# One-core decoder layer: batch 1's ranks, x1 and q moved to earlier steps, and batch 0's output projection moved ahead of the last set's maxima

## The chip, the cores and the metric

The kernel runs on one core of one Trainium2 chip. The metric is the device time of one execution in microseconds; lower is better. The time before is the median of 3 runs, 122.27 us (121.88 to 122.44).

## The reference, cut to what matters

Two sequences (batches 0 and 1) of 256 rows of width 128 go through a decoder layer.

```
x1 = layernorm(x + where(rank(x @ router) < 128, x[flipped], 0))
x2 = layernorm(x1 + crossattention(x1, ctx))      # 16 heads of width 8, 512 context rows
y  = layernorm(x2 + shared_expert(x2) + sum over 8 experts, the best 2 by sigmoid score)
```

The attention inside the first block is overwritten by the flipped rows, so only the selection of the 128 rows with the highest router score (the "rank") remains of it. q, k, v and the output projection of the cross attention have biases.

## The kernel before, in words

TensorE (PE), VectorE (DVE), ScalarE (ACT) and GpSimd (POOL) each have one program written out by hand, tied together by semaphores. Each engine works its program strictly in order.

**Opening.** Batch 0's router scores are dotted on DVE, spread over a tile by ACT (`spread_weights`), transposed on PE (`spread_rows`, L961), and counted on DVE (`rank_rows`, L671, with two instructions of L677). PE also projects k and v of both batches. From x1 of batch 0 comes `q_first` (L996) and from it the first band of q; `k_select_into` (L942, a "high" and a "low" matmul of 512 columns) makes the first band of k.

**Attention steps n = 0 to 31.** Four heads form a set `g`; batch 0 has sets 0 to 3 and batch 1 sets 4 to 7. In step n PE issues `scores(n)` (L1024) into one of two `ring` banks, and DVE takes the negated row maxima of it (L875, 128x1024). `scores(n)` for n >= 2 waits for the maxima of step n-2. Every fourth step has the set's maxima complete. POOL then splits them in two parts (`max_parts`, L356 and L357, waiting for `maxima` >= 4(g+1)), PE adds them to q in `max_rows(g)` (L1067, L1070) in step 4g+5, and ACT copies the result (`q_max_of`, L504). From step 6 on PE also issues the transposed scores (`scores_t`, L1058) of a unit, ACT their exponentials (L513), and PE the products with v (`p_v`, L1082) eight steps later.

**Side work.** The table `SIDE` says which selections are issued in which step: `("k0", s)` and `("k1", s)` are k bands of batch 0 and 1, `("q0", s)` q bands of batch 0, `("x1T", 1)` the transposes of batch 1's x1, `("q1", 0)` its q projection (L981), `("q1s", i)` its q bands in pairs. Side work, transposed scores and maxima share three `e_bank` banks in turn (`take_slot` waits until ACT, or the engine named, has emptied the item three before). `keep_busy` (L927) issues matmuls of ones whose result nobody reads: 2 of them in each of the steps 6, 7 and 8 (`FILLED`), and one ahead of each `k0`/`k1` item in a step after 3.

**Batch 1's x1.** Its ranks are counted by DVE after the maxima of step 3. POOL's program goes on with them only behind the first set's maxima:

```
for g in range(B * SETS):
    max_parts(g)
    if g == 0:
        residual_1()            # L324, L326, L329; signals residual_ready
        power(1, TT)            # L310, waits for DVE's var_eps
        ...                     # x1 of batch 1, L376, two instructions
```

DVE waits for `residual_ready` after the maxima of step 5, and then computes the statistics (L628, L633, L635) before it goes on to the maxima of step 6.

**The chain of a batch.** `CHAIN` is the way from the attention's output to the expert layer: transposes of the output (`oT`), division on DVE, `hT`, the bias on DVE (`ht`, L773), the output projection `attn_out` (L1119), the residual and statistics on DVE, x2 (L641), its transposes (`x2T`, L1128) and the router. For batch 0 they are issued in steps 31, 32, 33, 35 and 37, each at the end of its step. In step 33 `max_rows(7)` is issued before `attn_out(0)`. From step 36 on PE issues the expert layer (L1156, L1173), nine feed-forward units per batch.

Of the kernel before, what the change touches and what calls it, by code (L numbers as in the profile page):

```python
# [16 lines left out]
TT, SC, IC = T // P, S // P, INNER // P  # L17
# [18 lines left out]
E_BANKS = 3  # L36
# [8 lines left out]
def max_step(g):  # L45
    return 4 * g + 5


def unit_of(n):
# [4 lines left out]

SIDE = {0: (("k0", 1),), 1: (("k0", 2),), 2: (("k0", 3), ("q0", 1)), 3: (("k1", 0), ("q0", 2)),
        4: (("k1", 1), ("k1", 2)), 5: (("k1", 3),), 8: (("q0", 3),), 9: (("x1T", 1),), 10: (("q1", 0),), 14: (("q1s", 0),),
        18: (("q1s", 1),)}

FILLED = (6, 7, 8)

# [5 lines left out]
def e_ring():  # L68

    slots = []  # L70
    for n in range(FIRST_EXPERT):
        if unit_of(n) is not None:
            slots += [("half", unit_of(n), 0), ("half", unit_of(n), 1)]
        slots += SIDE.get(n, ())
        slots += [("max", g) for g in range(B * SETS) if max_step(g) == n]
        slots += [(kind, 0) for kind, at in zip(CHAIN, CHAIN_AT[0]) if at == n]
    return slots


# [11 lines left out]
def decoder_layer(nc, x_rows, x_flip, row_router, ctx_t, wq_bq, wk_bk, wv, wo_wr, bv_bo_br, w_gate, w_up, w_down, out):  # L91
    ctx = ExitStack()
    with ctx:
# [97 lines left out]

        k_bank = (ring[1][:, 0, :], ring[1][:, 1, :])
        v_bank, k_sel_bank = (ring[0][:, 0, :], o_bank[:, :]), ring[0][:, 1, :]
        rank_bank = (e_bank[0], o_bank)
        x1T_bank, q_first, q_bank = e_bank[2], e_bank[0][:, 0:T], e_bank[1][:, 0:T]

        g_bank, u_bank = (ring[0][:, 0, :], ring[1][:, 0, :]), (ring[0][:, 1, :], ring[1][:, 1, :])
# [80 lines left out]
        def _(pool):  # L278
# [90 lines left out]
# [3 lines that stand above are left out]
                    residual_1()  # L372
                    power(1, TT).then_inc(rstd_ready, 1)
                    pool.wait_ge(rstd_ready, 1)
                    for t in range(TT, 2 * TT):
                        last = nc.gpsimd.tensor_scalar(x1[:, t, :], pre_ln[:, t, :], moments[:, t, 0:1], rstd[:, t:t + 1],  # L376
                                                       ALU.subtract, ALU.mult)
                    last.then_inc(x1_ready, 1)
                if g == 1:
                    residual_2()  # L380
                if g == 2:
                    split_q(1)
                    link(nc.gpsimd.memset(earlier8[:, :, :, :], 1.0))
                    nc.gpsimd.affine_select(out=earlier8[:, :, :, :], in_=earlier8[:, :, :, :], compare_op=ALU.is_gt, fill=0.0,
                                            base=0, pattern=[[0, TT], [1, EXPERTS], [-1, EXPERTS]],
                                            channel_multiplier=0).then_inc(earlier8_ready, 1)
                for i in range(done, min(2 * FFNS, done + (0, 3, 3, 3, 3, 3, 3, 0)[g])):
                    split_weights(i)
                    done = i + 1
# [19 lines left out]
        def _(act):  # L409
# [40 lines left out]
            def k_band_of(s):  # L450
                act.wait_ge(k_sel_full, s + 1)
                band_of(0, s, k_sel_bank).then_inc(k_band_ready, 1)
# [117 lines left out]
            q_first_hi()  # L570
            act.wait_ge(one_rows_ready, 1)
            k_band_of(0)
            v_of(1)
            copy_q(0)
            for n in range(FIRST_EXPERT):
                if n in (17, 25, 33):
                    copy_o((n - 17) // 8)
                if unit_of(n) is not None:
                    exps(unit_of(n))
                if n == 0:  # L580
                    spread_weights(1)
                for item in SIDE.get(n, ()):
                    if item[0] == "x1T":
                        copy_x1t(1)
                    elif item[0] == "q1":
                        copy_q(1)
                    else:
                        empty(item)
                if n == 37:
                    tanh_of(0)  # L590
                for g in range(B * SETS):
                    if n == max_step(g):
                        q_max_of(g)
# [20 lines left out]
        def _(dve):  # L614
# [56 lines left out]
            def rank_rows(b):  # L671
                lo = TT * b
                if b == 0:
                    dve.wait_ge(later_ready, 1)
                dve.wait_ge(rw_rows, b + 1)
                for t in range(TT):
                    last = nc.vector.scalar_tensor_tensor(out=junk[:, t, :], in0=rank_bank[b][:, 0:T],  # L677
                                                          scalar=rw[:, lo + t:lo + t + 1], in1=later[:, t, :], op0=ALU.subtract,
                                                          op1=ALU.is_gt, accum_out=rank[:, lo + t:lo + t + 1])
                last.then_inc(rank_done, 1)  # L680
# [191 lines left out]
            for n in range(STEPS_ATT):  # L872
                g, t, jp = n // 4, n // 2 % 2, n % 2
                dve.wait_ge(scores_full, n + 1)
                nc.vector.tensor_reduce(neg_max[:, g, t, 2 * jp:2 * jp + 2], ring[n % 2][:, :, :], AX.X,  # L875
                                        ALU.max, negate=True).then_inc(maxima, 1)
                if n == 3:
                    rank_rows(1)
                if n == 5:
                    dve.wait_ge(residual_ready, 1)  # L880
                    statistics_of(pre_ln, TT)
                    variance_of(TT)
# [40 lines left out]
        def _(pe):  # L923
# [11 lines left out]
            def high(sel, s):  # L935
                return sel[:, 4 * I_OF[s]:4 * I_OF[s] + 4, :, :].rearrange("p h n k -> p (h n k)")
# [24 lines left out]
            def spread_rows(b):  # L961
                if b == 0:
                    pe.wait_ge(ident_ready, 1)
                pe.wait_ge(rw_ready, b + 1)
                for t in range(TT):
                    last = nc.tensor.transpose(rank_bank[b][:, P * t:P * t + P], rw_wide[:, TT * b + t, :], ident[:, :])
                last.then_inc(rw_rows, 1)

            def x1_transposed_into(dst, b):
                pe.wait_ge(x1_ready, b + 1)  # L970
# [4 lines left out]
            def q_proj_into(dst, b):  # L975
# [3 lines left out]
                else:  # L979
# [2 lines left out]

            pe.wait_ge(ones_ready, 1)
            keep_busy(e_bank[2], 14)
            spread_rows(0)
            k_proj(0)
            k_proj(1)
            v_proj(0, range(SC))
# [2 lines left out]
            pe.wait_ge(rank_done, 1)  # L991
            nc.tensor.matmul(q_first, bq_band[:, :, :, :].rearrange("p h n k -> p (h n k)"), all_one[:, :], start=True, stop=False)
            x1_transposed_into(x1T_bank, 0).then_inc(x1T_full, 1)
            v_proj(1, range(1))
            pe.wait_ge(x1t_ready, 1)
            nc.tensor.matmul(q_first, wq_band[:, :, :, :].rearrange("p h n k -> p (h n k)"), x1t[:, 0, :], start=False,  # L996
                             stop=True).then_inc(q_full, 1)
            pe.wait_ge(sel_ready, 3)
            k_select_into(k_sel_bank, 0, 0).then_inc(k_sel_full, 1)
            q_proj_into(q_bank, 0).then_inc(q_full, 1)  # L1000
            v_proj(1, range(1, SC))

            def scores(n):
                dst = ring[n % 2]
# [23 lines left out]
            def take_slot(item):  # L1028

                i = SLOT_OF[item]  # L1030
                if i == 0:
                    pe.wait_ge(x1t_ready, 1)
                elif i == 1:
                    pe.wait_ge(q_band_ready, 1)
                elif i == 2:
                    pe.wait_ge(q_sb_ready, 1)
                else:
                    kind = SLOTS[i - E_BANKS][0]
                    if kind in BY_ACT:
                        pe.wait_ge(slot_act, taken_by_act(SLOTS[i - E_BANKS]))  # L1040
                    else:
                        freed, times = {"oT": (h_ready, 1), "hT": (ht_ready, 1), "attn": (attn_ready, 1),
                                        "x2T": (x2t_ready, 1), "router": (logits_ready, 1)}[kind]
                        pe.wait_ge(freed, times)
                return slot_bank(item)
# [75 lines left out]

            def x2_transposed(b):
                dst, full = chain_dst("x2T", b)
                if b == 1:
                    pe.wait_ge(attn_ready, 2)
                pe.wait_ge(x2_ready, b + 1)
                for t in range(TT):
                    last = nc.tensor.transpose(dst[:, P * t:P * t + P], x2[:, TT * b + t, :], ident[:, :])  # L1128
                last.then_inc(full, 1)
# [49 lines left out]
            def side(n, item):  # L1179
                kind, i = item  # L1180
                dst = take_slot(item)
                if kind in ("k0", "k1"):
                    if n > 3:
                        keep_busy(dst, 1)
                    last = k_select_into(dst[:, :], int(kind == "k1"), i)
# [12 lines left out]
            for n in range(STEPS):  # L1198
# [3 lines left out]
                    scores_t(unit_of(n))  # L1202
                for item in SIDE.get(n, ()):
                    side(n, item)
                if n == 2:

                    pe.wait_ge(v_ready, 2)
                    spread_rows(1)
                for g in range(B * SETS):
                    if n == max_step(g):  # L1210
                        max_rows(g)
                if n in FILLED:
                    if n == FILLED[0]:

                        pe.wait_ge(rank_done, 2)
                    keep_busy(o_bank, 2)
                if n == FIRST_EXPERT - 1:
                    for part in EARLY_UP[n]:
# [5 lines left out]
                    p_v(v // 2 - 1, 1)  # L1224
                if n < FIRST_EXPERT:
                    for kind, at in zip(chain, CHAIN_AT[0]):
                        if n == at:
                            kind(0)
                if n in EARLY_UP and n < FIRST_EXPERT - 1:
                    for part in EARLY_UP[n]:  # L1230
# [49 lines left out]
```

## Time and profile before

| | |
|---|---|
| runs before | 122.27 us (121.88 to 122.44, 3 runs) |
| the profiled execution | 122.03 us, its span 120.3 us |
| mean granted TensorE clock | 0.993 |
| PE busy | 112.2 us, 93% of the span |
| DVE, ACT, POOL busy | 91.8, 73.6, 51.3 us |
| maxima of all steps (L875) | 32 of 1.22 us, 38.2 us |

The page gives the share that each engine is busy. The chain of waits leads back from the last instruction; the timeline says in which order an engine did its work, what it waited for and how long. The profiled execution's own time is 1.73 us above its span.

### The profile page before, as it was taken

What the parts mean: (1) busy time and instruction counts of PE and PEld (TensorE: products, weight loads), DVE (VectorE), ACT (ScalarE), POOL (GpSimd) and SP (SyncE); (2) the same over time, 40 slices, a digit from 0 to 9 for tenths busy, and PEclk for the clock granted to TensorE, in tenths of its full rate; (3) what the DMA queues carried; (4) which work ended last, traced back from release to release, by engine and by line L of the source; (5) the groups of instructions that cost most, each with busy time, mean ns of one, the idle gap of its engine ahead of it and who ended that gap; (6) DMA issues with size and microseconds to landing.
All of it is one profiled execution on the core that took longest, in us unless ns stands there. A gap on an engine that the chain in (4) does not pass through costs nothing.

```text
span 120.3 us, 2679 instructions
## 1 busy us (share of the span) xinstructions
PE 112.2 (93%) x976; PEld 85.4 (71%) x976; DVE 91.8 (76%) x194; ACT 73.6 (61%) x161; POOL 51.3 (43%) x105
## 2 busy tenths in 40 slices
PE   5998999899999999999997999999999999999920
PEld 5956756685555654655563577999999999999920
DVE  6499599987888788998825357975996799965672
ACT  0865786586988978988767573445465524645200
POOL 7852033489798948659302000222434204422211
PEclk9999999999999999999999999999999999999997
DMA  1846998000000000000000000000000000100001
GB/s 38 240 159 245 195 424 367 0 0 0 3 8 0 0 0 5 0 0 5 0 0 0 5 0 0 0 0 5 0 0 0 3 0 8 44 0 0 5 0 44
DMA packets 2877, 5.43 MB, mean 45 GB/s; under 512 B 432, under 2 KB 2224, under 8 KB 2480
## 3 DMA queue, kind: packets, MB, share of 16 engines
q1 hardware_dynamic: 2000, 4.40, 11.0%
q10 hardware_dynamic: 864, 0.85, 2.2%
q8 instruction: 8, 0.13, 0.5%
q14 instruction: 5, 0.04, 0.1%
HBM read 4.99 MB, written 0.26 MB: 44 GB/s over the span
## 4 chain that ended last, share of the span: by engine, by line
PE 79%; DVE 5%; issue 5%; DMA 4%; POOL 2%; ACT 1%; POOLq 1%; SPq 0%; DVEq 0%
PE ring L1156 21%; PE o_bank L1082 14%; PE e_bank L1173 11%; PE ring L1024 9%; PE e_bank L1058 7%; DMA flip_sb<-x_flip_dram 4%; PE e_bank L944 2%; PE e_bank L1067 2%; PE o_bank L927 1%; PE e_bank L945 1%; PE e_bank L949 1%; PE e_bank L1070 1%; PE e_bank L1119 1%; PE e_bank L981 1%; PE e_bank L927 1%
## 5 line engine op out<-in xcount | busy, mean ns | idle before, releaser
L875 DVE TENSOR_REDUCE neg_max<-ring 128x2 f32<-128x1024 f32 x32 | 38.2, 1222 | 5.9 <-PE ring L1024 5.7
L513 ACT ACTIVATE probs<-e_bank 128x512 f32<-128x512 f32 x64 | 34.3, 596 | 9.1 <-PE e_bank L1058 8.5
L406 POOL TENSOR_TENSOR x<-x,scaled 128x256 f32<-128x256 f32 x14 | 10.4, 744 | 30.0 <-ACT scaled L557 17.8
L1082 PE MATMUL o_bank<-probs,v_aug 128*32 128x256 f32 x256 | 20.2, 391 | 0.0
L1058 PE MATMUL e_bank<-q_max,k_band 32*128 32x256 f32 x128 | 18.8, 325 | 0.3 <-ACT q_max L504 0.3
L1173 PE MATMUL e_bank<-wd_sb,ctx_sb 128*128 128x128 f32 x140 | 18.3, 274 | 0.0
L1173 PEld LDWEIGHTS e_bank<-wd_sb,ctx_sb 128*128 128x128 f32 x140 | 17.0, 191 | 0.0
L1024 PE MATMUL ring<-k_band,q_band 32*128 32x512 f32 x64 | 16.0, 494 | 0.0
L817 DVE SCALAR_TENSOR_TENSOR silu<-tanh_sb,ring 128x512 f32<-128x512 f32 x18 | 12.3, 685 | 4.7 <-ACT tanh_sb L541 4.4
L825 DVE TENSOR_TENSOR ctx_sb<-ring,silu 128x512 f32<-128x512 f32 x18 | 12.4, 691 | 3.6 <-PE e_bank L1173 3.2
L557 ACT ACTIVATE scaled<-e_bank,weight 128x128 f32<-128x128 f32 x24 | 7.5, 366 | 11.8 <-PE e_bank L1173 11.8
L1058 PEld LDWEIGHTS e_bank<-q_max,k_band 32*128 32x128 f32 x128 | 12.5, 183 | 2.0 <-issue 0.9
L1024 PEld LDWEIGHTS ring<-k_band,q_band 32*128 32x128 f32 x64 | 5.9, 181 | 11.0 <-issue 8.7
L541 ACT ACTIVATE tanh_sb<-ring 128x512 f32<-128x512 f32 x18 | 10.8, 602 | 4.6 <-PE ring L1156 4.2
L1156 PE MATMUL ring<-x2t_hi,wg_hi 128*128 128x256 f32 x36 | 11.6, 323 | 0.0
L310 POOL TENSOR_TENSOR rstd<-var_eps,neg_half 128x2 f32<-128x2 f32 x5 | 3.6, 713 | 16.6 <-DVE var_eps L635 11.9
L1156 PE MATMUL ring<-x2t_hi,wu_hi 128*128 128x256 f32 x36 | 10.2, 282 | 0.0
L1156 PE MATMUL ring<-x2t_hi,wu_lo 128*128 128x256 f32 x36 | 10.1, 279 | 0.0
L1156 PE MATMUL ring<-x2t_lo,wu_hi 128*128 128x256 f32 x36 | 10.1, 279 | 0.0
L1156 PE MATMUL ring<-x2t_hi,wg_lo 128*128 128x256 f32 x36 | 10.0, 279 | 0.0
L1156 PE MATMUL ring<-x2t_lo,wg_hi 128*128 128x256 f32 x36 | 10.0, 279 | 0.0
L927 PE MATMUL e_bank<-all_one 128*128 128x128 f32 x34 | 7.0, 376 | 1.3 <-DVE all_one L646 1.3
(172 smaller groups left out, 202.3 us busy)
## 6 DMA issues: line engine op xcount, KB each, us to landing
wg_sb<-w_gate_dram SPq DMA_DIRECT2D x1, 1152.0 KB, 5.1
wu_sb<-w_up_dram SPq DMA_DIRECT2D x1, 1152.0 KB, 8.0
wd_sb<-w_down_dram SPq DMA_DIRECT2D x1, 1152.0 KB, 10.3
ctx_sb<-ctx_t_dram ACTq DMA_DIRECT2D x2, 256.0 KB, 5.6
flip_sb<-x_flip_dram SPq DMA_DIRECT2D x2, 128.0 KB, 5.3
x_sb<-x_rows_dram ACTq DMA_DIRECT2D x1, 128.0 KB, 4.4
x_sb<-x_rows_dram SPq DMA_DIRECT2D x1, 128.0 KB, 5.4
out_dram<-x SPq DMA_DIRECT2D x1, 128.0 KB, 1.8
```

Of the source, the lines that this page charges most:

```text
L406: nc.gpsimd.tensor_tensor(x2_b, x2_b, scaled[:, m % 2, :], ALU.add).then_inc(added, 1)
L513: nc.scalar.activation(probs[:, w % 3, 2 * jp + half, :, :], src[:, :].rearrange("p (c t) -> p c t", c=2), ACT.Exp, scale=SCALE).then_inc( ...
L541: nc.scalar.activation(tanh_sb[:, f % 2, :], g_bank[f % 2], ACT.Tanh, scale=0.5).then_inc(tanh_done, 1)
L817: nc.vector.scalar_tensor_tensor(out=silu2[:, f % 2, :], in0=tanh_sb[:, f % 2, :], scalar=1.0, in1=g_bank[f % 2], op0=ALU.add, op1=ALU.mul ...
L825: nc.vector.tensor_tensor(hidden[:, f % 2, :, :].rearrange("p c t -> p (c t)"), u_bank[f % 2], silu2[:, f % 2, :], ALU.mult).then_inc(hidd ...
L875: nc.vector.tensor_reduce(neg_max[:, g, t, 2 * jp:2 * jp + 2], ring[n % 2][:, :, :], AX.X, ALU.max, negate=True).then_inc(maxima, 1)
L927: nc.tensor.matmul(dst[:, 0:P], all_one[:, 0:P], all_one[:, 0:P], start=True, stop=True)
L1024: last = nc.tensor.matmul(dst[:, jj, :], q_band[band, b, s, P * t:P * t + P], k_band[band, b, s, :], start=True, stop=True, tile_position= ...
L1058: last = nc.tensor.matmul(dst[:, T * cc:T * cc + T], k_band[band, b, s, P * c:P * c + P], q_max[band, g % 2, :], start=True, stop=True, ti ...
L1082: last = nc.tensor.matmul(o_bank[32 * j:32 * j + 32, 0:T], v_aug[:, b, 2 * cp + cc, 4 * I_OF[s] + j, :], probs[:, w % 3, j, cc, :], start= ...
L1156: last = nc.tensor.matmul(dst[f % 2][:, T * c:T * c + T], w[:, e, P * c:P * c + P], x[:, b, :], start=(k == 0), stop=(k == 2))
L1173: last = nc.tensor.matmul(rows_of(f, t), hidden[:, f % 2, c, P * t:P * t + P], wd_sb[:, e, c, :], start=(c == 0), stop=(c == IC - 1))
```

## The change

The sides move: batch 1's ranks are a side item of step 1 (DVE counts them after the maxima of step 1), `k1` 0 to 2 move to steps 2 to 4, `q0` 1 and 2 to steps 3 and 4, `x1T` from step 9 to 6, `q1` from 10 to 7, and the `q1s` from 14 and 18 to 10 and 14. DVE waits for the residual and computes batch 1's statistics after the maxima of step 3 instead of step 5. ACT spreads batch 1's router scores before it copies v of batch 1. POOL splits batch 1's q behind the maxima of set 1 instead of set 2. In the opening the high part of the first k selection is issued before `q_first` and the low part behind it, and all of v of batch 1 is projected after q. In step 33 `attn_out(0)` is issued before `max_rows(7)`, with its bank ahead in the turn, and three `keep_busy` stand before the transposes of x2 of batch 0.

```diff
-SIDE = {0: (("k0", 1),), 1: (("k0", 2),), 2: (("k0", 3), ("q0", 1)), 3: (("k1", 0), ("q0", 2)),
-        4: (("k1", 1), ("k1", 2)), 5: (("k1", 3),), 8: (("q0", 3),), 9: (("x1T", 1),), 10: (("q1", 0),), 14: (("q1s", 0),),
-        18: (("q1s", 1),)}
+SIDE = {0: (("k0", 1),), 1: (("k0", 2), ("rank", 1)), 2: (("k0", 3), ("k1", 0)), 3: (("q0", 1), ("k1", 1)), 4: (("q0", 2), ("k1", 2)),
+        5: (("k1", 3),), 6: (("x1T", 1),), 7: (("q1", 0),), 8: (("q0", 3),), 10: (("q1s", 0),), 14: (("q1s", 1),)}
...
+        slots += [("attn", 0)] if n == CHAIN_AT[0][2] else []
         slots += [("max", g) for g in range(B * SETS) if max_step(g) == n]
-        slots += [(kind, 0) for kind, at in zip(CHAIN, CHAIN_AT[0]) if at == n]
+        slots += [(kind, 0) for kind, at in zip(CHAIN, CHAIN_AT[0]) if at == n and kind != "attn"]
...
                 if g == 1:
+                    split_q(1)
                     residual_2()
                 if g == 2:
-                    split_q(1)
...
             k_band_of(0)
+            spread_weights(1)
             v_of(1)
...
-                if n == 0:
-                    spread_weights(1)
...
+                if n == 1:
+                    rank_rows(1)
                 if n == 3:
-                    rank_rows(1)
-                if n == 5:
                     dve.wait_ge(residual_ready, 1)
                     statistics_of(pre_ln, TT)
                     variance_of(TT)
...
             x1_transposed_into(x1T_bank, 0).then_inc(x1T_full, 1)
-            v_proj(1, range(1))
+
+            pe.wait_ge(sel_ready, 3)
+            pe.wait_ge(k_hi_ready, 1)
+            nc.tensor.matmul(k_sel_bank, high(sel_k_hi, 0), k_hi[:, 0, :], start=True, stop=False)
             pe.wait_ge(x1t_ready, 1)
             nc.tensor.matmul(q_first, wq_band[:, :, :, :].rearrange("p h n k -> p (h n k)"), x1t[:, 0, :], start=False,
                              stop=True).then_inc(q_full, 1)
-            pe.wait_ge(sel_ready, 3)
-            k_select_into(k_sel_bank, 0, 0).then_inc(k_sel_full, 1)
+            pe.wait_ge(k_lo_ready, 1)
+            nc.tensor.matmul(k_sel_bank, low(0, 1), k_lo[:, 0, :], start=False, stop=True).then_inc(k_sel_full, 1)
             q_proj_into(q_bank, 0).then_inc(q_full, 1)
-            v_proj(1, range(1, SC))
+            v_proj(1, range(SC))
...
             def x2_transposed(b):
                 dst, full = chain_dst("x2T", b)
+                if b == 0:
+                    keep_busy(dst, 3)
...
-                if n == 2:
-
-                    pe.wait_ge(v_ready, 2)
-                    spread_rows(1)
+                if n == CHAIN_AT[0][2]:
+
+                    attn_out(0)
                 for g in range(B * SETS):
                     if n == max_step(g):
                         max_rows(g)
                 if n in FILLED:
                     if n == FILLED[0]:
 
-                        pe.wait_ge(rank_done, 2)
+                        pe.wait_ge(v_ready, 2)
                     keep_busy(o_bank, 2)
...
```

## Rows read from the trace of the kernel before

**Rows 1.** The page, busy time and share of the span of TensorE.

```profile
PE 112.2 (93%) x976; PEld 85.4 (71%) x976; DVE 91.8 (76%) x194; ACT 73.6 (61%) x161; POOL 51.3 (43%) x105
```

**Rows 2.** Windows of one set each: length, busy time of each engine, granted clock.

```profile
34.45:40.07 5.62, 5.62 (x66) 3.20 (x66) 4.66 (x5) 5.08 (x12) 5.15 (x12) 1.00 0.02 4
...
45.80:50.88 5.08, 5.08 (x62) 2.76 (x62) 4.75 (x5) 4.74 (x11) 3.63 (x9) 1.00 0.00 0
```

**Rows 3.** Timeline of DVE, steps 0 to 6: start, length, instructions, idle before.

```profile
14.37 3.49 DVE L875 TENSOR_REDUCE neg_max<-ring 128x2 f32<-128x1024 f32 x3 [1.11 <-PE ring L1024]
...
19.23 0.48 DVE L677 SCALAR_TENSOR_TENSOR junk<-o_bank,rw,later 128x256 f32<-128x256 f32 x1
...
20.04 2.59 DVE L875 TENSOR_REDUCE neg_max<-ring 128x2 f32<-128x1024 f32 x2
22.55 0.48 DVE L628 BATCH_NORM_STATS2 stats<-pre_ln 128x6 f32<-128x128 f32 x2
...
23.34 0.17 DVE L635 TENSOR_SCALAR var_eps<-moments 128x2 f32<-128x2 f32 x1
23.42 1.22 DVE L875 TENSOR_REDUCE neg_max<-ring 128x2 f32<-128x1024 f32 x1
```

**Rows 4.** Timeline of POOL behind the first set's maxima.

```profile
19.39 0.20 POOL L356 CAST max_wide<-neg_max 128x8 fp32r<-128x8 f32 x1 [3.15 <-DVE neg_max L875]
19.67 0.21 POOL L357 TENSOR_TENSOR max_wide<-neg_max,max_wide 128x8 fp32r<-128x8 f32 x1
20.22 0.24 POOL L324 TENSOR_SCALAR kept<-rank 128x2 f32<-128x2 f32 x1 [0.34 <-DVE junk L677]
20.55 0.62 POOL L326 TENSOR_TENSOR pre_ln<-flip_sb,kept 128x256 f32<-128x256 f32 x1
21.24 0.73 POOL L329 TENSOR_TENSOR pre_ln<-pre_ln,x_sb 128x256 f32<-128x256 f32 x1
23.59 0.72 POOL L310 TENSOR_TENSOR rstd<-var_eps,neg_half 128x2 f32<-128x2 f32 x1 [1.62 <-DVE var_eps L635]
24.42 1.60 POOL L376 TENSOR_SCALAR x<-pre_ln,moments,rstd 128x128 f32<-128x128 f32 x2
```

**Rows 5.** Timeline of PE, steps 5 to 10.

```profile
22.47 0.50 PE L1024 MATMUL ring<-k_band,q_band 32*128 32x512 f32 x2
23.29 0.51 PE L1058 MATMUL e_bank<-q_max,k_band 32*128 32x256 f32 x4 [0.32 <-ACT q_max L504]
23.73 0.71 PE L927 MATMUL o_bank<-all_one 128*128 128x128 f32 x4
...
27.64 0.44 PE L972 MATMUL e_bank<-ident,x 128*128 128x128 f32 x2
...
29.31 0.70 PE L981 MATMUL e_bank<-x1t,wqb_sb 128*128 128x256 f32 x2
```

**Rows 6.** Chain that ended last, fillers of step 8 and batch 0's way: start, length.

```profile
26.84 0.44 PE o_bank L927 x4
...
60.47 0.50 DVE ht L773
61.01 0.38 PE e_bank L1067
...
62.13 0.66 PE e_bank L1119 x4
...
65.08 0.61 DVE x L641 x2
65.83 0.41 PE e_bank L1128 x2
```

**Rows 7.** Windows of PE at the end: length, busy, granted clock.

```profile
115.00:116.00 1.00, 0.16 (x2) 1.00 0.00 0
...
117.00:118.00 1.00, 0.00 (x0) 1.00 0.00 0
118.00:119.00 1.00, 0.00 (x0) 0.81 0.03 11
```

More of the change, by code:

```diff
@@ L193, in decoder_layer @@
         v_bank, k_sel_bank = (ring[0][:, 0, :], o_bank[:, :]), ring[0][:, 1, :]
-        rank_bank = (e_bank[0], o_bank)
+        rank_bank = (e_bank[0], e_bank[(SLOT_OF[("rank", 1)] + 2) % E_BANKS])
         x1T_bank, q_first, q_bank = e_bank[2], e_bank[0][:, 0:T], e_bank[1][:, 0:T]
@@ L579, in _ @@
                     exps(unit_of(n))
-                if n == 0:
-                    spread_weights(1)
                 for item in SIDE.get(n, ()):
+                    if item[0] == "rank":
+                        continue
                     if item[0] == "x1T":
@@ L674, in rank_rows @@
                     dve.wait_ge(later_ready, 1)
-                dve.wait_ge(rw_rows, b + 1)
+                if b == 0:
+                    dve.wait_ge(rw_rows, 1)
+                else:
+                    dve.wait_ge(slot_full, SLOT_OF[("rank", 1)] + 1)
                 for t in range(TT):
@@ L966, in spread_rows @@
                     last = nc.tensor.transpose(rank_bank[b][:, P * t:P * t + P], rw_wide[:, TT * b + t, :], ident[:, :])
-                last.then_inc(rw_rows, 1)
+                return last
             def x1_transposed_into(dst, b):
@@ L984, in _ @@
             keep_busy(e_bank[2], 14)
-            spread_rows(0)
+            spread_rows(0).then_inc(rw_rows, 1)
             k_proj(0)
@@ L1041, in take_slot @@
                     else:
-                        freed, times = {"oT": (h_ready, 1), "hT": (ht_ready, 1), "attn": (attn_ready, 1),
+                        freed, times = {"rank": (rank_done, 2), "oT": (h_ready, 1), "hT": (ht_ready, 1), "attn": (attn_ready, 1),
                                         "x2T": (x2t_ready, 1), "router": (logits_ready, 1)}[kind]
@@ L1123, in x2_transposed @@
                 dst, full = chain_dst("x2T", b)
+                if b == 0:
+                    keep_busy(dst, 3)
                 if b == 1:
@@ L1181, in side @@
                 dst = take_slot(item)
-                if kind in ("k0", "k1"):
+                if kind == "rank":
+                    last = spread_rows(1)
+                elif kind in ("k0", "k1"):
                     if n > 3:
@@ L1226, in _ @@
                     for kind, at in zip(chain, CHAIN_AT[0]):
-                        if n == at:
+                        if n == at and kind is not attn_out:
                             kind(0)
```

## The prediction

> **What bounds the kernel now.** I began with the page: TensorE is busy for 112.2 of 120.3 us [rows 1]. The next view is the windows, cut where one set of four steps ends and the next begins: PE is busy for the whole of each, 5.08 of 5.08 us in a plain set and 5.62 of 5.62 in a set that also carries a pair of batch 1's q bands, while DVE has 4.75 and ACT 4.74 [rows 2]. So from the first exponentials on, PE's instruction stream sets the pace, with DVE only 0.33 us per set behind it. What counts in such a stretch is how much work PE has (a move within it changes nothing) and every moment in which PE stands idle (it comes back nowhere). Last come the timelines of the stretch that the change rearranges: steps 0 to 6 on DVE [rows 3], POOL behind the first set's maxima [rows 4] and PE [rows 5], then the chain of waits around batch 0's x2 [rows 6]. The reader is to see who waits for whom around 19 to 25 us. In the stretch up to step 5 DVE hardly rests: three maxima in 3.49 us (1.16 each), the ranks in 0.81 (19.23 to 20.04), two maxima in 2.59, the statistics in 0.87 (22.55 to 23.42).
>
> **The opening.** The high part of the k selection takes the place of v's first chunk in the gap while ACT copies x1, and v's chunk goes behind q. PE issues the same matmuls up to the first scores, so I cost it at nothing: k's band gets ready a little earlier, but the first scores stand behind the v chunks on PE in both kernels. The same holds for ACT's spreading of the router scores ahead of v; the work that hides it is the first maxima on DVE. Its bounds are, as an estimate from the lengths of two small matmuls (0.44 [rows 5]), half of that gained and all of it lost; both go in the range.
>
> **Steps 0 to 5 on PE.** The sides are dealt out anew, but the list up to step 6 is the same, less one filler (only two k items are left in steps after 3), 0.22 us by half of what a pair costs in its cheaper form (0.44 [rows 6]). PE had come to the scores of step 6 at 22.47 without a wait [rows 5]; now it gets there at about 22.25. The rank transposes are two of the smallest matmuls, moved by one step.
>
> **DVE and POOL, the step that matters.** DVE's maxima 0 to 3 and the ranks, now between 1 and 2, need 4 x 1.16 + 0.81 us: from 14.37 they end at 19.82 [rows 3]. Then DVE waits for batch 1's residual. But POOL's program still has the residual *behind* `max_parts(0)`, which waits for all four maxima of set 0, so POOL starts on it only when DVE has reached its wait. That the ranks are ready two maxima earlier doesn't help. From the end of the maxima POOL's chain is [rows 4]: 0.16 to the first cast, 0.28 to the second part, 0.18 to `kept` (no wait for the ranks now, but the op before has to be done), 0.33 to the product, 0.69 to the sum, 0.73 for it. Together 2.37 us: the residual is ready at 22.19. Before, this chain ran while DVE had the ranks and two more maxima to do, and DVE waited for hardly anything; the cover is moved away, and DVE stands for 2.4 us. Queued behind that wait on DVE are the statistics (0.87) and the maxima of step 4. Statistics from 22.24, maxima 4 from 23.11 to 24.27, maxima 5 to 25.43.
>
> **Who waits for DVE.** PE can issue the scores of steps 4 and 5 meanwhile, the sides and `max_rows(0)`, but the scores of step 6 want maxima 4, and everything else of PE is queued behind them. PE stands from 22.3 to 24.3: 2.0 us idle. Next comes `x1T`, now in step 6. Batch 1's x1 follows the statistics: 0.79 to `var_eps`, 0.25 to the power, 0.83 to x1, 1.60 for it [rows 3, 4], so it is ready at 25.71. PE is through with the scores (0.43 of the 0.50 shown, as the next starts before their end) and the transposed scores (0.44, from 23.29 to 23.73) at 25.17 and waits another 0.6 us. After that, 0.44 for the transposes and 0.44 for the fillers (it is 0.64 of the 0.71 shown after narrow matmuls, 0.44 after full-width ones [rows 5, 6]), so that the scores of step 7 start at about 26.6 instead of 24.4. What is won back: the 0.32 us that PE waited for ACT's q_max copy in step 6 [rows 5], as the copy now is done long before, and the filler, 0.22. `x1T` (0.44 [rows 5]) and `q1` (0.63 of the 0.70 shown) only change their step, as do the two pairs of q bands (5.62 against 5.08, some 0.54 each [rows 2]); PE issues them in either case and was saturated in the steps that they leave. In idle time: 2.0 + 0.6 - 0.32 - 0.22 = 2.06 us, rounded to 2.1. POOL's split of batch 1's q now stands in set 1, a cast and a subtraction of 256 elements, 1.35 us by the nearest rows of that size (0.62 and 0.73 [rows 4]). Behind it on POOL stand additions that nobody needs before step 33, weight splits, and the parts of set 2. It costs between nothing and some tenths there, and I take nothing, as it is work moved by one set.
>
> **Step 33 and the fillers.** Batch 0's bias is done on DVE at 60.97, and the projection started at 62.13 because `max_rows(7)` and a `p_v` stood before it [rows 6]. Now it starts at 61.0, and x2 comes 1.1 us earlier, at 64.6. PE used to stand for the 0.81 us between 65.02 and 65.83. But the three fillers are issued before the wait, whether it is needed or not: 3 x 0.22, plus up to 0.2 for the change from narrow tiles, 0.66 to 0.86. The transposes take 0.41 after an idle and may take 0.22 in a stream. So 1.22 us (0.81 + 0.41) become 0.88 to 1.27; a gain of 0.34 to a loss of 0.05, I take 0.15 gained. The last q_max copy is 0.66 later, hidden because the transposed scores that read it are issued two steps later.
>
> **Sum.** 122.03 + 2.1 - 0.15 = 123.98 us for the profiled execution. The median shown is 0.24 above that execution, so by it 124.2; I give 124.1.
>
> **Where one row and a rule meet: the clock.** PE's last matmul ends at 115.16, the granted clock is still 1.00 in the window of 117 to 118, and falls in that of 118 to 119 [rows 7]: an engine idle for over 2.8 us had kept its 2.4 GHz. The new idle is 2.0 us, so the sum takes no loss of clock. The Trainium skill (TensorE: Matmul & The Clock Gate, "A second HAM failure mode: psum-queue depth-cycling") says that short idles which come often between groups of matmuls can also drop the engine to half its rate, and this is the shape of 2.0 us idle, 0.9 of work, 0.6 idle. By that rule the result is rival A; no row here shows it.
>
> **Rival A, the clock falls between 22 and 26 us.** Against it stand the last rows [rows 7]. If PE has 1.2 GHz from step 6 through step 8, where it has some 4.5 us of work (22.47 to step 9's transposes at 27.64, less the wait and the scores ahead of them [rows 5]), up to 4.5 us are added, half of it more likely, as parts of the steps are waits: 125.5 to 128.5.
>
> **Rival B, the stall is absorbed.** If PE ran ahead enough, or the sets after it had slack that nobody shows, DVE's stall would be made up by 32 steps. DVE has 0.33 us per set in hand, so it could catch up 2 us in six sets, but PE, with 5.08 of 5.08, can't [rows 2]. It needs hidden waits inside PE's "busy". That would give 121.9 to 123.
>
> **Rival C, faster.** The mechanism is the same wait, short: if POOL delivered the residual within about 0.4 us of maxima 3, PE's arrival 0.22 earlier, the q_max wait of 0.32 filled by x1T and the 0.15 at x2 would remain, 0.7 in all: 121.3 to 121.6. It decides at a wait of DVE of about 1 us, and by POOL's order it is 2.4. The early projection is its other half: were the fillers fully hidden, 0.8 rather than 0.15 would be won there.
>
> **Chances.** The forecast, a DVE wait of 1.8 to 2.8 us that passes to the end: 0.73, in itself 123.3 to 125.0. Rival A 0.13, B 0.08, C 0.06. The range has to leave out at most 2 in 10: it takes the forecast and the edges of A and B, 123.0 to 125.8. A difference under 0.5% (0.6 us) can't be told from no change. Slower by more than that: the forecast, A and a little of B, 0.88. Same: most of B, 0.06. Faster: C and the rest, 0.06.
>
> **What would show it.** In the changed kernel's timeline DVE should wait for POOL's L329 after maxima 3, for some 2.4 us, where nothing like it stood before; PE should be idle for 2 us before the scores of step 6, released by DVE's maxima, and for 0.6 us before `x1T`, released by POOL's x1. A plain set should still take 5.08 us. The projection should start right after `ht`, and PE's 0.81 us wait before x2's transposes should be gone, with three fillers in its place. The prediction is wrong if POOL's residual runs before `max_parts(0)` ends, if the sets become shorter, or if the granted clock falls below 1.00 around 25 us.

## The result, and the profile after

The changed kernel takes 129.18 us (129.06 to 129.30, 4 runs) against 122.11 us: 1.0589 times the time before, 95% interval 1.0569 to 1.0609. I had forecast 124.1 us in a range of 123.0 to 125.8. The side was right and the size was not: 7.1 us were lost, not the 1.95 of the sum. The clock also falls by itself in a few executions of the kernel before (8 of 51, at 126.3 to 128.0 us), and the ratios below leave such executions out on both sides.

The wait that was forecast is there. Timeline of DVE in the changed kernel (start, length, instructions, idle before and its releaser):

```profile
17.34 2.35 DVE L879 TENSOR_REDUCE neg_max<-ring 128x2 f32<-128x1024 f32 x2
22.00 0.49 DVE L629 BATCH_NORM_STATS2 stats<-pre_ln 128x6 f32<-128x128 f32 x2 [2.31 <-POOL pre_ln L329]
...
22.89 3.48 DVE L879 TENSOR_REDUCE neg_max<-ring 128x2 f32<-128x1024 f32 x3
```

DVE waits 2.31 us for POOL's L329 behind maxima 3, where it had worked on without such a wait [rows 3]. POOL does the same operations as in [rows 4]. Its residual (L329) comes no earlier, at 21.24 in both; only x1 (L376) comes 0.54 us earlier, at 23.88, as the statistics do:

```profile
19.76 0.20 POOL L356 CAST max_wide<-neg_max 128x8 fp32r<-128x8 f32 x1 [3.62 <-DVE neg_max L879]
...
21.24 0.73 POOL L329 TENSOR_TENSOR pre_ln<-pre_ln,x_sb 128x256 f32<-128x256 f32 x1
...
23.88 1.59 POOL L376 TENSOR_SCALAR x<-pre_ln,moments,rstd 128x128 f32<-128x128 f32 x2
```

PE behind it, from the scores of step 6 to those of step 8:

```profile
24.16 0.50 PE L1031 MATMUL ring<-k_band,q_band 32*128 32x512 f32 x2 [1.76 <-DVE neg_max L879]
24.50 0.40 PE L1065 MATMUL e_bank<-q_max,k_band 32*128 32x256 f32 x4
25.62 0.66 PE L976 MATMUL e_bank<-ident,x 128*128 128x128 f32 x2 [0.73 <-ACT probs L513]
26.07 1.06 PE L931 MATMUL o_bank<-all_one 128*128 128x128 f32 x4
27.06 0.79 PE L1031 MATMUL ring<-k_band,q_band 32*128 32x512 f32 x2
...
30.22 0.79 PE L1031 MATMUL ring<-k_band,q_band 32*128 32x512 f32 x2
```

Two idle stretches, 1.76 and 0.73 us. The second is put down to an exponential, but the code doesn't have `x1T` wait for it: it waits for x1, whose last instruction on POOL ends at 23.88 + 1.59 = 25.47, in the same moment. Then comes what the sum did not have: the scores take 0.79 instead of 0.50 us [rows 5], the fillers 1.06 instead of 0.71. The windows of PE (length, busy, granted clock) show why:

```profile
24.00:25.00 1.00, 0.73 (x6) 1.00 0.00 0
25.00:26.00 1.00, 0.38 (x2) 0.72 0.00 0
26.00:27.00 1.00, 1.00 (x6) 0.50 0.07 16
34.00:38.00 4.00, 4.00 (x29) 0.50 0.01 2
38.00:39.00 1.00, 1.00 (x14) 0.50 0.00 0
39.00:40.00 1.00, 1.00 (x17) 0.95 0.00 0
```

The granted clock is 1.00 (2.4 GHz) up to 25 us, 0.72 on average from 25 to 26 and 0.50 (1.2 GHz) after that, so it falls at about 25.4 us, and it is back at about 39.1: 13.7 us at the lower level, though PE is recorded busy for all of it from 25.62 us on. Afterwards a plain set takes the time that it had, 5.05 of 5.05 us against 5.08 [rows 2]:

```profile
47.15:52.20 5.05, 5.05 (x63) 2.74 (x59) 4.72 (x5) 4.67 (x10) 3.61 (x9) 1.00 0.00 0
```

### The profile page after: what moved, and what is told of

Read it like the earlier page. It is cut to its first block, busy times and chain, and to the rows that moved or that the text cites. A ratio compares the mean times of both kernels' runs of the same rounds, so it can differ in the third digit from the quotient of the medians.

```text
span 127.6 us, 2687 instructions
## 1 busy us (share of the span) xinstructions
PE 117.4 (92%) x980; PEld 88.9 (70%) x980; DVE 92.0 (72%) x194; ACT 74.1 (58%) x161; POOL 51.4 (40%) x105
## 4 chain that ended last, share of the span: by engine, by line
PE 75%; DVE 11%; issue 5%; DMA 3%; POOL 2%; ACT 1%; POOLq 1%; DVEq 0%
PE ring L1165 20%; PE o_bank L1089 15%; PE e_bank L1182 10%; PE ring L1031 8%; PE e_bank L1065 7%; DVE neg_max L879 5%; DMA x_sb<-x_rows_dram 3%; PE o_bank L931 2%; PE e_bank L1074 2%; DVE junk L681 1%; PE e_bank L953 1%; PE e_bank L985 1%; PE e_bank L1077 1%; PE e_bank L1126 1%; PE e_bank L976 1%
## 5 line engine op out<-in xcount | busy, mean ns | idle before, releaser
L1089 PE MATMUL o_bank<-probs,v_aug 128*32 128x256 f32 x256 | 21.1, 406 | 0.0
L1065 PE MATMUL e_bank<-q_max,k_band 32*128 32x256 f32 x128 | 19.7, 342 | 0.0
L1031 PE MATMUL ring<-k_band,q_band 32*128 32x512 f32 x64 | 17.4, 540 | 1.8 <-DVE neg_max L879 1.8
L1031 PEld LDWEIGHTS ring<-k_band,q_band 32*128 32x128 f32 x64 | 6.4, 197 | 14.3 <-issue 9.8
L1065 PEld LDWEIGHTS e_bank<-q_max,k_band 32*128 32x128 f32 x128 | 13.6, 200 | 1.8 <-issue 0.9
L1165 PE MATMUL ring<-x2t_hi,wu_hi 128*128 128x256 f32 x36 | 10.2, 283 | 0.0
L356 POOL CAST max_wide<-neg_max 128x8 fp32r<-128x8 f32 x8 | 1.6, 198 | 17.1 <-DVE neg_max L879 17.1
## 6 DMA issues: line engine op xcount, KB each, us to landing
flip_sb<-x_flip_dram SPq DMA_DIRECT2D x2, 128.0 KB, 5.2
x_sb<-x_rows_dram ACTq DMA_DIRECT2D x1, 128.0 KB, 4.1
x_sb<-x_rows_dram SPq DMA_DIRECT2D x1, 128.0 KB, 5.2
out_dram<-x SPq DMA_DIRECT2D x1, 128.0 KB, 1.8
```

The source lines that it names most:

```text
L1031: last = nc.tensor.matmul(dst[:, jj, :], q_band[band, b, s, P * t:P * t + P], k_band[band, b, s, :], start=True, stop=True, tile_position= ...
L1065: last = nc.tensor.matmul(dst[:, T * cc:T * cc + T], k_band[band, b, s, P * c:P * c + P], q_max[band, g % 2, :], start=True, stop=True, ti ...
L1089: last = nc.tensor.matmul(o_bank[32 * j:32 * j + 32, 0:T], v_aug[:, b, 2 * cp + cc, 4 * I_OF[s] + j, :], probs[:, w % 3, j, cc, :], start= ...
L1165: last = nc.tensor.matmul(dst[f % 2][:, T * c:T * c + T], w[:, e, P * c:P * c + P], x[:, b, :], start=(k == 0), stop=(k == 2))
```

## The experiments

**The residual ahead of the first set's maxima.** In the changed kernel POOL's `residual_1()` moves out of the loop:

```diff
+            residual_1()
             for g in range(B * SETS):
                 max_parts(g)
                 if g == 0:
-                    residual_1()
```

> The changed kernel with one edit: POOL does batch 1's residual before it waits for the first set's maxima. Theory S (the whole loss is DVE's wait for the residual and what it starts, PE's idle time and the fall of the granted clock): the ranks end at 17.4 us, the residual takes 1.8 us from there, so it is ready by 19.3, before maxima 3 end at 19.7; DVE's wait of 2.3 us goes, PE is not idle before the scores of step 6, the granted clock stays 1.00 around 25 us, and the time falls below the kernel before, to 121.2 to 122.0 us. Rival P (the moved sides of steps 2 to 8 cost PE time or the clock by themselves): the granted clock still falls around 25 us and the time stays above 124 us.

Measured: 121.65 us (12 runs), ratio 0.997 (0.9955 to 0.9986). DVE and POOL in its timeline:

```profile
18.45 0.73 POOL L329 TENSOR_TENSOR pre_ln<-pre_ln,x_sb 128x256 f32<-128x256 f32 x1
...
19.53 0.48 DVE L629 BATCH_NORM_STATS2 stats<-pre_ln 128x6 f32<-128x128 f32 x2
```

The residual is ready at 19.18, the statistics follow maxima 3 with no wait, the clock is 1.00 in every window from 18 to 42 us. One moved call takes back all of the 7 us and 0.4 more. Theory S holds: with the wait gone, the moved sides by themselves cost nothing that these runs could show.

**The idle time filled, the wait left in.** The fillers go in, and PE's wait for `v_ready` moves with them from step 6 to step 5.

```diff
+                if n == 5:
+                    pe.wait_ge(v_ready, 2)
+                    keep_busy(o_bank, 7)
                 if n in FILLED:
-                    if n == FILLED[0]:
-
-                        pe.wait_ge(v_ready, 2)
                     keep_busy(o_bank, 2)
...
                 elif kind == "x1T":
+                    keep_busy(dst, 2)
                     last = x1_transposed_into(dst, 1)
```

> The changed kernel with 7 fillers (matmuls of ones) on PE in step 5, in front of the wait for the scores of step 6, and 2 in front of the transposes of batch 1's x1. DVE's wait stays as it is. Theory C (PE's idle time itself is worth 2 us, as predicted, and the other 5 us are the granted clock): the clock stays 1.00, DVE still waits 2.3 us, and the time is 123.9 to 124.5 us. Rival D (the clock is only a sign, the waits behind it cost the time): the time stays above 127 us.

Measured: 123.34 us (6 runs), ratio 1.0114 (1.0092 to 1.0137). Its timelines have the wait and the fillers, and its mean granted clock is 1.00:

```profile
21.86 0.49 DVE L629 BATCH_NORM_STATS2 stats<-pre_ln 128x6 f32<-128x128 f32 x2 [2.31 <-POOL pre_ln L329]
...
22.10 1.78 PE L931 MATMUL o_bank<-all_one 128*128 128x128 f32 x14
24.02 0.50 PE L1031 MATMUL ring<-k_band,q_band 32*128 32x512 f32 x2
```

The scores of step 6 come at 24.02 and came at 24.16, so no useful work is more than some 0.2 us earlier up to there, and yet most of the loss is gone: 1.0589 less 1.0114 is 0.0475 of the time before, or 5.8 us, and that is the clock's share. The timelines give the same: from the scores of step 6 to those of step 12 it is 15.56 us in the changed kernel (24.16 to 39.72) and 9.66 us here (24.02 to 33.68), 5.9 us less. Theory C holds, though 0.6 us below its range. The wait itself costs 1.0114 less 0.997, or 1.8 us.

**Only the second stretch filled** (2 fillers before `x1T`, the 7 left out).

> The changed kernel with 2 fillers in front of the transposes of batch 1's x1 only; the first idle stretch of 1.76 us stays. If the first stretch alone brings the clock down: as the changed kernel, 128 to 129.5 us. If it takes both idle stretches together: the clock stays 1.00 and the time is about 124 us.

Measured: 128.94 to 138.89 us in 4 runs, none near 124. In its trace the first stretch is 1.73 us long, the second has gone, and the clock falls all the same:

```profile
24.05 0.50 PE L1031 MATMUL ring<-k_band,q_band 32*128 32x512 f32 x2 [1.73 <-DVE neg_max L879]
...
24.00:26.00 2.00, 1.95 (x14) 0.95 0.04 8
26.00:28.00 2.00, 2.00 (x10) 0.50 0.00 0
```

The first stretch is enough. PE had been at work again for over 1.5 us, from 24.05, when the clock fell.

**One part of the change alone in the kernel before**: the residual's wait and the statistics after maxima 3.

```diff
                 if n == 3:
                     rank_rows(1)
-                if n == 5:
                     dve.wait_ge(residual_ready, 1)
```

> The kernel before with one part of the change alone: DVE waits for the residual and computes the statistics after maxima 3 instead of 5; ranks, x1's transposes and all sides stay where they were. DVE should wait 1.9 us (from the end of the ranks at 20.04 to the residual at 21.97), and maxima 4 end at about 24.1, so that PE is idle for 1.6 us before the scores of step 6. Theory S, with the clock kept: 0.32 us of q_max wait comes back, 1.3 us slower than before, 123.4 us. If this stretch brings the clock down: 126 to 129 us.

Measured: 127.34, 127.37, 129.77 and 133.19 us. The two lowest give a ratio of 1.0433 (1.0401 to 1.0465); the other two, at a mean clock of 0.93 and 0.90, lost more, one of them beyond the range expected. In the profiled execution (127.34 us) DVE waits 1.87 us, PE 1.60, and the clock is low from about 25.5 to 35.8 us, by the averages of 0.76 and 0.56 in the two windows below:

```profile
21.80 0.48 DVE L628 BATCH_NORM_STATS2 stats<-pre_ln 128x6 f32<-128x128 f32 x2 [1.87 <-POOL pre_ln L329]
...
23.95 0.49 PE L1023 MATMUL ring<-k_band,q_band 32*128 32x512 f32 x2 [1.60 <-DVE neg_max L875]
...
25.00:26.00 1.00, 1.00 (x9) 0.75 (x8) 1.00 (x2) 0.80 (x2) 0.26 (x1) 0.76 0.00 0
34.00:36.00 2.00, 2.00 (x14) 0.56 (x15) 1.02 (x1) 1.40 (x3) 0.00 (x0) 0.56 0.00 0
```

So the wait and the statistics, moved forward by two steps in DVE's program, carry most of the loss. The low level lasts 10.2 us here and 13.7 us in the changed kernel; what ends it the runs don't show.

**Half of the first stretch filled** (3 fillers instead of 7, none before `x1T`).

> The changed kernel with 3 fillers in front of the scores of step 6, so that the first idle stretch shrinks from 1.76 us to about 1.1 us; the second of 0.7 us stays, and so does DVE's wait. If 1.1 us of idle is short enough: clock 1.00, about 123.3 us as with the idle time wholly filled. If not: 128 us or more, in some or all runs.

Measured: 123.28 us in one run at a mean clock of 0.995, 127.86 to 132.90 in the three others at 0.90 to 0.96. With idle stretches of 1.03 and 0.72 us (read in the run of 127.86) the clock held once in four. There is no safe length between 0.3 and 1.8 us that these runs would name.

**The part in step 33 alone, in the kernel before**, with its three fillers, and then without them.

```diff
+                if n == CHAIN_AT[0][2]:
+                    attn_out(0)
                 for g in range(B * SETS):
                     if n == max_step(g):
                         max_rows(g)
...
                 dst, full = chain_dst("x2T", b)
+                if b == 0:
+                    keep_busy(dst, 3)
```

> The kernel before with the part in step 33 alone: the output projection ahead of the last set's maxima, and three fillers before x2's transposes. Theory F (as predicted: the idle time of 0.81 us is won and the fillers put 0.78 us of PE work in its place): -0.15 us, so within 0.3 us of the kernel before. Rival E (the early projection is worth its 1.1 us on the chain): 0.7 us faster or more.

> The kernel before with the early output projection alone, without the three fillers before x2's transposes. Theory F (the fillers gave back most of what the early projection wins): 0.8 us faster than before, ratio about 0.9935, against 0.9973 with them. Rival: the fillers kept the clock up in the expert layer; then no faster than with them.

Measured: 0.9973 (0.9960 to 0.9987) with the fillers, 0.9931 (0.9913 to 0.9950) without, the clock 1.00 throughout in both profiles. PE at the end of step 35, first with and then without:

```profile
64.46 0.64 PE L1083 MATMUL o_bank<-probs,v_aug 128*32 128x256 f32 x8
65.03 0.94 PE L928 MATMUL e_bank<-all_one 128*128 128x128 f32 x6
65.80 0.38 PE L1131 MATMUL e_bank<-ident,x 128*128 128x128 f32 x2
```

```profile
64.30 0.64 PE L1083 MATMUL o_bank<-probs,v_aug 128*32 128x256 f32 x8
64.90 0.41 PE L1129 MATMUL e_bank<-ident,x 128*128 128x128 f32 x2
```

Without fillers x2's transposes follow the last `p_v` at once; with them 0.77 us of work nobody needs stands between. The early projection is worth 0.8 us and the fillers give back 0.5 of it. Theory F holds.

**The fillers of the change taken out of the repaired kernel, and then those of steps 6 to 8.** The repaired kernel is `residual_first`. First the three `keep_busy` before x2's transposes go, then also the two of each of the steps 6, 7 and 8; the third kernel has one in each of these steps.

> The kernel with the residual first, and the three fillers before batch 0's x2 transposes taken out. There x2 is ready at 64.45 us and PE is free at 64.61, so the fillers hide no wait; theory F: 0.6 to 0.75 us faster than with them, about 121.0 us (against 122.27 before), clock 1.00 throughout. Rival: PE gets a wait of its own there, or the clock falls; 121.5 us or more.

> As residual_first_no_x2_fillers, and the 2 fillers of each of the steps 6, 7 and 8 taken out as well (this leaves two single ones ahead of k items). PE issued 1.65 us of them in steps in which DVE waited for PE 0.85, 0.70 and 0.32 us. If the clock holds: up to 1.4 us faster than that kernel, 119.7 to 120.3. If the gaps in steps 6 to 8 that are opened bring the clock down, as 1.76 us of idle did: 124 us or more.

> As residual_first_no_x2_fillers, with 1 filler instead of 2 in each of the steps 6, 7 and 8. PE work falls by 3 x 0.22 us in steps in which DVE waits for PE: 0.5 to 0.7 us faster than that kernel (ratio to before about 0.988) if the clock holds in all runs; if it falls in some as it did without any filler, runs of 122 us and more among those of 120.7.

Measured: 0.9930 (0.9907 to 0.9953), 121.31 us, without those before x2; that is 0.4% below `residual_first`, less than the 0.6 to 0.75 us expected but of the kind. With none in steps 6 to 8 either, 11 runs spread from 120.70 to 133.21 us with a median of 122.98; none is in the 119.7 to 120.3 us expected if the clock held, nine took 122.02 us or more, and seven of these nine stayed below the 124 us expected of a fall. The profiled one (123.02 us) has the clock at 0.50 from 26.0 to 32.8 us, with only 0.31 us of recorded idle time before it from 20 us on. Here the fall costs less, with 6.8 us at the low level. With one per step, 0.9880 (0.9860 to 0.9901), 120.81 us: five runs of 120.49 to 121.01 and one of 124.79. This last kernel is the fastest here by its median; it may also be nearer to the edge, by that one run.

**The kernel before without the six fillers of steps 6 to 8.**

> The kernel before with the 2 fillers of each of the steps 6, 7 and 8 taken out; its side work of x1 and q stays in steps 9 and 10. If the fillers earned their place, the clock falls around 25 us and the time is 125 us or more; if they didn't, it is 0.3 to 1 us faster than before, as DVE is nearly as slow as PE there.

Measured: 122.56, 124.00, 127.78 and 127.88 us. Two of the four are below the 125 us expected. In the profile (124.00 us) PE is idle for 0.33 and 0.37 us before step 8's scores, and the clock is low from about 25.4 to 32.1 us. The fillers had earned their place: without them the kernel before loses its clock at the same place, around 25.4 us, that the change hollowed out.

## Why the prediction was wrong, point by point

- **The opening at nothing and the sides at one filler less (0.22 us): not contradicted.** The repaired kernel at 0.9970 and the step-33 part alone at 0.9973 leave 0.04 us for all of them, and each ratio is uncertain by about 0.2 us, so these runs can't tell 0.22 us from nothing. The 0.32 us of q_max wait is won only where DVE's wait hides it: in `residual_first` PE still waits 0.33 us there.
- **DVE waits 2.4 us for POOL's residual: right,** 2.31 us, and gone when POOL's order is changed.
- **PE's idle time passes to the end: right in kind, a little large.** 1.76 and 0.73 us of idle against 2.0 and 0.6. The term was 2.1 us; 1.8 us is what the wait costs with the clock up. The prediction's own times had said so: 26.6 less 24.4, less the 0.44 of `x1T`, is 1.76, and the sum doesn't follow them. The fillers behind `x1T`, put at 0.44 from a piece of the chain [rows 6], take 0.54 with the clock up (25.66 to 26.20 in `idle_filled`).
- **Step 33: right in kind, small in size.** 0.15 us forecast, 0.33 measured (0.9973, with 0.16 on either side); 0.8 us without the fillers.
- **The clock: this is the step that failed.** The prediction put it as "The new idle is 2.0 us, so the sum takes no loss of clock", from a row at the end of the kernel where the clock was up for over 2.8 us after the last matmul [rows 7]. That row shows one idle stretch in one place and one execution. It doesn't show that a shorter one elsewhere is safe: 1.73 us was enough in `second_filled`, 1.60 in `stall_alone`, and with the fillers of steps 6 to 8 gone 0.31 us of recorded idle was. It doesn't even hold for the same place: at the end of the changed kernel (below) the last matmul ends at 122.43 us and the clock falls at about 124.4, 2.0 us later. From last matmul to fall it is 3.5 us in the kernel before and 5.0 in `first_half_filled`. A forecast that stakes 2.0 us of idle on one such row has no margin. Rival A, given 0.13, was what happened, for a simpler reason than its shape of two stretches: filling the second changed nothing.
- **The price of rival A was too small as well.** It took the low level to end with step 8, at most 4.5 us, and so 125.5 to 128.5 us. It lasted for 13.7 us, into step 11. From the scores of step 7 to those of step 9 the changed kernel needs 32.94 - 27.06 = 5.88 us; the same instructions need 3.46 us in `residual_first` (24.32 to 27.78). The steps around them add the rest of the 5.8 us.

PE's windows at the end of the changed kernel:

```profile
122.00:123.00 1.00, 0.43 (x4) 1.00 0.00 0
123.00:124.00 1.00, 0.00 (x0) 1.00 0.00 0
124.00:125.00 1.00, 0.00 (x0) 0.72 0.00 0
```

The Trainium skill (TensorE: Matmul & The Clock Gate, "A second HAM failure mode: psum-queue depth-cycling") tells of short idles that come so often between groups of matmuls that the engine swings between its two levels. The traces agree in part: the clock fell behind 1.60 to 1.76 us of idle time, and behind 0.31 us in a kernel without fillers. But one stretch was enough (`second_filled`), and what followed was a single stretch of 6.7 to 13.7 us at the lower level, and no swinging. The same page's section "HAM oscillation — how this bites in real kernels" advises to order the work so that the engine stays at its higher level; here 7 + 2 fillers that compute nothing did that, and the kernel was 5.8 us faster.

## What to carry to other kernels

Before a wait is moved to an earlier place, read the program of the engine that will release it: here POOL's residual stood behind the very maxima that DVE had just finished, so the inputs were ready early and the result was not. Price an idle stretch of TensorE twice, once by its length and once by the clock at half rate behind it, for 7 to 14 us in these traces. Look for matmuls of ones in the code: the ones of steps 6 to 8 marked where the clock was close to falling. A filler was worth its time where PE would wait, and in steps 6 to 8, where the clock fell without any; before x2's transposes, ahead of an operand that is ready and with the clock at 1.00 either way, it was plain work.

## What the runs showed that I had not expected

The same engine kept 2.4 GHz for over 2.8 us without a matmul at the end of the kernel before [rows 7] and lost it behind 1.60 us in the middle. The fall in the middle came after work had begun again: in `second_filled` PE works from 24.05 us and the clock falls after 25.5. Once low, it stayed low for 10.2 us (`stall_alone`) and 13.7 us (the changed kernel) of work recorded without a gap. With stretches of 1.03 and 0.72 us the fall came in 3 of 4 runs. What decides it, and what ends it, stays open.
